# Layer 1 with its high and low input halves as one 512-column moving operand

## The edit

A layer-1 tile now issues 8 matmuls of 512 columns with the high weights, whose moving operand is the high and the low half of the input beside each other, and then 8 of 256 columns with the low weights into the first half of the bank. The second half of the bank holds the sum for the low input half. Each tile has a bank of its own (4, 5 or 6 in turn), it waits for the bank's previous tile alone, and it is evacuated after every tile: ScalarE rounds the first half of the bank to the high half of the next input, VectorE subtracts it and keeps the rest in a new buffer, and a second VectorE operation adds the second half of the bank. ScalarE's rounding sees the first half of the bank alone.

```diff
 def l1_bank(t, i):
-    return 4 + (PAIRS * t + i // 2) % 3
+    return 4 + (OT * t + i) % 3
...
+        l1_rest = sb("l1_rest", [P, 2, TOKENS])
...
+        l1_rest_ready = sem("l1_rest_ready")
...
             def layer1(q, t, i):
                 if i == 0:
                     pe.wait_ge(in1_landed[t % 2], 16 * (t // 2 + 1))
-                pair = PAIRS * t + i // 2
-                if i % 2 == 0 and pair >= 3:
-                    pe.wait_ge(in2_lo_ready, 2 * (pair - 3) + 2)
-                streamed(q, half_of(l1_bank(t, i), i), in1[t % 2])
+                g = OT * t + i
+                if g >= 3:
+                    pe.wait_ge(in2_lo_ready, g - 2)
+
+                slot, halves, sums1 = q % RING, in1[t % 2], bank[l1_bank(t, i)]
+                pe.wait_ge(hi_ready, q + 1)
+                for k in range(KT):
+                    product(sums1, [(hi_ring[:, slot, k, :], halves[:, :, k, :])], k == 0, False)
+                pe.wait_ge(lo_ready, q + 1)
+                product(sums1[:, 0:TOKENS], [(lo_ring[:, slot, k, :], halves[:, 0, k, :]) for k in range(KT)],
+                        False, True, tile_done)
...
-            def evacuate1(t, p):
-                act.wait_ge(tile_done, PLACE[1, t, 2 * p + 1] + 1)
-                for i in (2 * p, 2 * p + 1):
-                    act.activation(in2[t % 2][:, 0, i, :],
-                                   bank[l1_bank(t, i)][:, (i % 2) * TOKENS:(i % 2 + 1) * TOKENS],
-                                   ACT.Identity, bias=bias_sb[:, i:i + 1]).then_inc(in2_hi_ready, 1)
+            def evacuate1(t, i):
+                act.wait_ge(tile_done, PLACE[1, t, i] + 1)
+                act.activation(in2[t % 2][:, 0, i, :], bank[l1_bank(t, i)][:, 0:TOKENS],
+                               ACT.Identity, bias=bias_sb[:, i:i + 1]).then_inc(in2_hi_ready, 1)
...
             def after_tile(q):
                 layer, t, i = TILES[q]
-                if i % 2 == 1:
-                    if layer == 1:
-                        evacuate1(t, i // 2)
-                    else:
-                        evacuate2(t, i // 2)
+                if layer == 1:
+                    evacuate1(t, i)
+                elif i % 2 == 1:
+                    evacuate2(t, i // 2)
...
-            def evacuate1(t, p):
-                dve.wait_ge(in2_hi_ready, OT * t + 2 * p + 2)
-                for i in (2 * p, 2 * p + 1):
-                    dve.scalar_tensor_tensor(
-                        out=in2[t % 2][:, 1, i, :],
-                        in0=bank[l1_bank(t, i)][:, (i % 2) * TOKENS:(i % 2 + 1) * TOKENS],
-                        scalar=bias_sb[:, i:i + 1], in1=in2[t % 2][:, 0, i, :].bitcast(F32),
-                        op0=ALU.add, op1=ALU.subtract).then_inc(in2_lo_ready, 1)
+            def evacuate1(t, i):
+                g = OT * t + i
+                sums1 = bank[l1_bank(t, i)]
+                dve.wait_ge(in2_hi_ready, g + 1)
+                if g >= 2:
+
+                    dve.wait_ge(in2_lo_ready, g - 1)
+                dve.scalar_tensor_tensor(
+                    out=l1_rest[:, g % 2, :], in0=sums1[:, 0:TOKENS],
+                    scalar=bias_sb[:, i:i + 1], in1=in2[t % 2][:, 0, i, :].bitcast(F32),
+                    op0=ALU.add, op1=ALU.subtract).then_inc(l1_rest_ready, 1)
+                dve.wait_ge(l1_rest_ready, g + 1)
+                dve.tensor_tensor(in2[t % 2][:, 1, i, :], sums1[:, TOKENS:2 * TOKENS], l1_rest[:, g % 2, :],
+                                  ALU.add).then_inc(in2_lo_ready, 1)
```

## The computation

```python
x = x + L0(x)   # base x @ W.T, plus 2 * (gated mixture of 8 low-rank experts, two chosen per token)
x = x + L1(x)   # x @ W.T + b + (x @ (2*mask[b] - 1)) * coeff[b]
x = x + L2(x)   # x @ weight[adapter_ids[b]].T
x = x + L3(x)   # rank-16 adapter: (x @ B[id].T) @ A[id].T * 1.0
```

```python
output = jnp.einsum('bsi,oi->bso', hidden_states, W) + b
sign = (2 * mask - 1).astype(hidden_states.dtype)          # mask: (8, 1024, 1024), int32
diff = jnp.einsum('bsi,bio->bso', hidden_states, sign)
return output + diff * coeff[:, None, None]
```

## Where the time went without the edit

| what | value |
|---|---|
| time, median of 3 runs | 639.35 us (638.68 to 639.91) |
| the profiled execution: its own time / its span | 640.43 us / 638.6 us |
| TensorE matmul busy | 627.6 us (98% of the span) |
| VectorE busy | 383.4 us (60%) |
| ScalarE busy | 327.4 us (51%) |
| granted TensorE clock, mean | 0.999 of full speed |
| chain that ended last | PE 92%, DMA 4%, ACT 1%, DVE 1% |
| 250 to 270 us: PE / DVE / ACT busy, DMA share | 19.00 / 15.43 / 14.48 us of 20, 1.00 |
| 349 to 398 us (one batch): PE / DVE / ACT busy, DMA share | 49.00 / 37.89 / 34.77 us of 49, 0.72 |

### Its profile

The page is one execution under the profiler, slowest core; times in us unless marked ns, Lnnn a source line. Parts: engine busy times, 40 slices in busy tenths (PEclk is TensorE's granted clock), DMA queues, the critical chain, the costliest instruction groups (busy, mean ns, idle before and its releaser), DMA issues.

```text
span 638.6 us, 10886 instructions
## 1 busy us (share of the span) xinstructions
PE 627.6 (98%) x4424; PEld 589.7 (92%) x4424; DVE 383.4 (60%) x564; ACT 327.4 (51%) x430; POOL 6.4 (1%) x15
## 2 busy tenths in 40 slices
PE   7999999999999999999999999999999999999996
PEld 6978888888888889999999999999999999999996
DVE  4671422242141257797777777867957958958752
ACT  5341121112010236686686686676776766766551
POOL 1200000000000000000000000000000000000000
PEclk9999999999999999999999999999999999999999
DMA  7722291252213879996875876776776776576411
GB/s 278 317 68 98 92 337 66 67 201 96 67 66 99 262 256 336 389 337 197 320 237 198 309 235 210 286 239 208 294 242 210 296 231 214 179 220 207 128 67 67
DMA packets 49812, 131.31 MB, mean 206 GB/s; under 512 B 5730, under 2 KB 23138, under 8 KB 48738
## 3 DMA queue, kind: packets, MB, share of 16 engines
q1 hardware_dynamic: 45442, 122.75, 56.6%
q10 hardware_dynamic: 4320, 7.87, 3.3%
HBM read 105.43 MB, written 25.17 MB: 204 GB/s over the span
## 4 chain that ended last, share of the span: by engine, by line
PE 92%; DMA 4%; ACT 1%; DVE 1%; SPq 1%; issue 0%; POOL 0%; ACTq 0%
PE sums L325 92%; DMA raw<-in_mask 2%; DMA w_raw<-in_w 1%; DMA x<-x_stage 0%; DVE w_lo L664 0%; ACT w_hi L508 0%; SPq L199 0%; PE sums L415 0%; POOL w_raw L318 0%; DVE in L670 0%; ACT stage L589 0%; ACT in L516 0%; ACT hi_ring L557 0%; DVE x_stage L739 0%; SPq L248 0%
## 5 line engine op out<-in xcount | busy, mean ns | idle before, releaser
L325 PE MATMUL sums<-in,hi_ring 128*128 128x256 f32 x2048 | 266.7, 283 | 1.0 <-ACT hi_ring L557 1.0
L325 PEld LDWEIGHTS sums<-in,hi_ring 128*128 128x128 f32 x2048 | 255.0, 192 | 1.3 <-ACT hi_ring L557 1.2
L765 DVE TENSOR_TENSOR lo_ring<-raw,hi_ring 128x1024 fp32r<-128x1024 f32 x128 | 156.0, 1219 | 24.8 <-ACT hi_ring L557 24.3
L557 ACT ACTIVATE hi_ring<-raw 128x1024 fp32r<-128x1024 f32 x128 | 134.8, 1053 | 30.9 <-PE sums L325 19.9
L325 PE MATMUL sums<-in,lo_ring 128*128 128x256 f32 x1024 | 143.7, 283 | 0.0
L325 PE MATMUL sums<-in,w_hi 128*128 128x512 f32 x512 | 136.2, 398 | 1.7 <-ACT in L516 0.9
L325 PEld LDWEIGHTS sums<-in,lo_ring 128*128 128x128 f32 x1024 | 132.1, 192 | 0.0
L325 PEld LDWEIGHTS sums<-in,w_hi 128*128 128x128 f32 x512 | 93.2, 188 | 19.9 <-issue 1.4
L739 DVE TENSOR_TENSOR x_stage<-sums,x_stage 128x512 fp32r<-128x512 f32 x32 | 22.1, 690 | 130.4 <-ACT x_stage L536 130.4
L536 ACT ACTIVATE x_stage<-sums 128x512 fp32r<-128x512 f32 x32 | 19.1, 598 | 154.8 <-PE sums L325 151.9
L753 DVE TENSOR_TENSOR raw<-raw,w_full 128x1024 f32<-128x1024 f32 x64 | 78.1, 1220 | 27.0 <-ACT raw L546 26.7
(11 more groups left out here) (75 smaller groups left out, 254.3 us busy)
## 6 DMA issues: line engine op xcount, KB each, us to landing
raw<-in_mask SPq DMA_DIRECT2D x64, 512.0 KB, 4.5
raw<-in_w SPq DMA_DIRECT2D x64, 512.0 KB, 4.1
x<-x_stage SPq DMA_DIRECT2D x64, 256.0 KB, 2.7
in<-x SPq DMA_DIRECT2D x8, 2048.0 KB, 9.1
raw_x<-in_x SPq DMA_DIRECT2D x16, 512.0 KB, 6.7
out<-stage ACTq DMA_DIRECT2D x30, 256.0 KB, 3.9
w_raw<-in_w SPq DMA_DIRECT2D x8, 512.0 KB, 11.9
w_full<-in_w SPq DMA_DIRECT2D x8, 512.0 KB, 4.7
```

What stands on the lines that cost most here:

```text
L325: mm = pe.matmul(o, w, v, start=first and n == 0, stop=last and n == len(parts) - 1, skip_group_check=True)
L557: act.activation(hi_ring[:, q % RING, :, :], raw[:, q % RAW_RING, :, :], ACT.Copy).then_inc(hi_ready, 1)
L765: dve.tensor_tensor(lo_ring[:, q % RING, :, :].rearrange(flat), raw[:, q % RAW_RING, :, :].rearrange(flat), hi_ring[:, q % RING, :, :].bit ...
```

## Measured

New time over old: 0.9981, so close to no change.

The kernel took 638.10 us as the median of 20 runs (636.29 to 639.38), the one before 639.47 us (638.68 to 640.14). The ratio is 0.9981, with a 95% interval of 0.9974 to 0.9988: 0.19% faster, beyond the measurement's uncertainty. The gain is 1.37 us. The profiled execution took 637.61 us. These lines are from the page of the kernel after: span, busy time by engine, the chain that ended last, and groups of instructions (with count | busy us, mean ns | idle before). SPq, ACTq and DVEq are the sequencers of these engines.

The account below looks back on a forecast made before the run. The prediction took TensorE, busy for 98% of the span, to set the end. It added 3.2 us of stall to 639.35 us and subtracted 5.6 us saved by wide matmuls, giving 637.0 us, range 633.3 to 640.3.

Parts of the forecast that it names:

- Gain per tile: Layer-1 tiles: 8 wide matmuls replace 16 narrow ones, saving 0.105 us per tile; 5.6 us over the 53 tiles left.
- Where the stall is: Start of layers 1 to 3: tile 7 waits for tile 4's evacuation, behind tile 7's low weights in VectorE's program.
- The size of the stall: First layer-2 tile about 3.2 us later, as VectorE needs about 3.45 us per tile against TensorE's 2.77.
- The late mask: First seven layer-1 tiles: gain lost, as tile 7 waits for the mask transfer anyway; VectorE idle 4.03 us before.
- No stall later on: Layer-1 tiles mostly alternating with layer-2 tiles: VectorE some 89% busy, and 53 tiles give back 5.6 us.
- strongest rival: Seven later runs of three layer-1 tiles: VectorE's 0.68 us lack shows in each, 4.8 us more, 641.8 us; slower: 0.15.

Follow-up runs that it names:

- second profile: The unchanged kernel of the change, run and profiled once more: median 637.61 us, ratio 0.9975 to the kernel before; the profiled execution took 638.62 us.

## Looking back

### Why the prediction was right, and which terms were mis-sized

**The main cause.** The change made the kernel 1.37 us faster, and that is what is left of two effects. The wide matmuls save 0.087 us per layer-1 tile, 4.59 us in the 53 tiles behind the start of layers 1 to 3 (352.25 us in the place of 356.84). The bank per tile gives most of that back in the first eleven tiles: TensorE waits there for an evacuation which VectorE reaches only behind its work on a late mask. With eight banks for the first eight tiles, and all else as in the change, the kernel took 634.42 us and not 638.10.

The cost can be taken apart by the time from ScalarE's step on the late mask to the first layer-2 tile. It was 13.86 us before. A bank per tile with narrow matmuls and one evacuation step makes it 15.70, 1.84 more. Wide matmuls, still with one evacuation step and thus without the low half's sum in the result, make it 15.38, 0.32 less. VectorE's second evacuation step makes it 16.48, 1.10 more. It costs that almost only through the wait: with eight banks and both steps the time was 13.79. So the change costs 2.62 us there. In a second profile the granted clock fell as well and it was 17.38, another 0.90 more. Against the 4.59 us saved this gives 1.97 us faster at full clock and 1.07 us with the lower clock, if the mask lands equally late; the difference of the medians, 1.37 us, lies between.

By medians alone the parts look larger: the bank per tile costs 3.5 us (a ratio of 1.0054), the wide matmuls save 5.6 us (642.77 and 637.15 us), and the second step costs about 1 us (0.9981 against 0.9965 of the time before; the intervals, 0.9974 to 0.9988 and 0.9951 to 0.9978, just overlap, so its size is rough). The kernel with narrow matmuls took 641.37 and 641.65 us at a mean clock of 0.998 and 642.77 to 643.34 us at 0.995, and its median is one of the latter.

**The forecast** was 637.0 us, in a range of 633.3 to 640.3; 638.1 was measured. The direction and the mechanism were right; the gain per tile and the stall were both put too high, with opposite effects on the time, and a cost of the clock was not in the sum.

- *Gain per tile.* The prediction took 0.227 us for a 512-column matmul, from layer 0 where wide matmuls follow each other, and came to 0.105 us saved per tile. In layer 1 the eight wide ones took 1.84 us, 0.230 each, and 53 tiles saved 4.59 us, 0.087 each. This term missed by 53 x 0.018 = 1.0 us, about as much as the forecast did (1.1 us).
- *Where the stall is.* The prediction said that tile 7 would wait for the evacuation of tile 4, which VectorE reaches behind the low weights of tile 7. The trace shows that: a wait of 2.60 us, ended by the second evacuation step, at the first tile behind VectorE's idle time (tile 6 waited 0.20 us before it). Eight banks brought the wait down to 0.73 us, ended by the high weights, and two banks moved the first stall to tile 3 and the first layer-2 tile to 276.96 us.
- *The size of the stall.* The prediction had 3.2 us. If the later gain of 4.59 us holds in every execution, the medians imply 638.10 - (639.47 - 4.59) = 3.2 us. This agreement is partly luck. At full clock the stall was 2.62 us, 0.6 us less: VectorE took 265.68 - 262.56 = 3.12 us per tile and not 3.45, as the durations in a row overlap by about 0.09 us at each step and the two evacuation steps with their hand-over took 262.56 - 261.70 = 0.86 us and not 1.0. Against that stands a cost that was not in the sum: in the second profile the granted clock fell to 0.50 behind a wait of 3.08 us and stayed there for nearly the whole of the next tile, 0.9 us lost. The Trainium skill, page "TensorE: Matmul & The Clock Gate", section "Part 1: The HAM clock gate", says that "the default state is throttled, and activity releases the throttle"; the second profile agrees, with 0.50 (1.2 GHz) granted behind the idle time, while the first one stayed at 1.00 behind a wait of 2.60 us.
- *The late mask.* The prediction wrote off the gain of the first seven tiles because tile 7 waits for a mask anyway, and began VectorE's backlog there. Both hold: from narrow to wide matmuls, with a bank per tile, the first eleven tiles took 33.96 us and not 34.13, 0.17 us less, where eleven times 0.087 would be 0.96. With the 2 MB input of the next batch loaded behind three more tiles, VectorE's idle time ahead of tile 7 was gone and the kernel took 634.05 us, in the place of 638.10.
- *No stall later on.* The prediction expected the alternating part to give back all of its gain, and named stalls in each run of three layer-1 tiles as its strongest rival. TensorE waits nowhere between the first layer-2 tile and the last batch; the stretch was 352.25 us in every kernel with wide matmuls, with one or two evacuation steps and with two or three banks. VectorE was 85% busy there (41.67 of 49 us), not 89%.

**What stays open.** The lower clock was seen in one profile. The slower executions of the narrow kernel with a bank per tile, at a mean clock of 0.995 in the place of 0.998, fit a lower clock behind the stall, but none of them was profiled. Among the 20 runs of the change, mean clock and time don't go together cleanly (637.58 us at 0.994, 639.38 us at 0.996), so the moment at which the mask lands probably varies as well. How much each has in the medians was not separated. Two kernels were not tried: the change with the evacuation moved ahead of the next tile's low weights in VectorE's program, which would test the order directly, and the kernel before with its masks loaded first, which would tell how much of the 634.05 us belongs to that order of transfers alone.

### What to carry to other kernels

Before merging two accumulations into one wider matmul, count what else the wider result takes: here the wait for a bank was the price (1.84 us), and the extra VectorE step cost time (1.10 us) almost only through that wait. Look where the wait for a free buffer stands in the releasing engine's program order; if it is behind work for the very tile that waits, idle time of that engine can turn into a stall of the bottleneck. Take a matmul's rate from the order in which it will run, and the time per tile of a busy engine from the distance of its starts and not from the sum of its durations.

### What the runs showed of the hardware

- A 256-column matmul with its own weight load was issued every 0.120 us (16 in 1.92 us) and a 512-column one every 0.227 us behind another wide one (16 in 3.63 us, in layer 0), 0.230 us on average where eight wide and eight narrow ones take turns (8 in 1.84 us). Twice the narrow distance is 0.240 us, so a wide matmul saves only 0.010 to 0.013 us. The Trainium skill, page "TensorE: Matmul & The Clock Gate", section "Back-to-back issue gap", gives N / 2.4 + 2.5 ns for isolated matmuls of N columns at full clock, by which an estimate is 109 and 216 ns. The traces here differ: both shapes lie about 11 ns above it, and the saving of 10 to 13 ns is four to five times its 2.5 ns. The measurement decides.
- In one execution of the change, after TensorE had stood idle for 3.08 us, the granted clock fell to 0.50 (1.2 GHz) within the first microsecond of new work (from 262.80 us on) and was back at full speed in the window from 266.30 us. The same kernel in another execution, idle for 2.60 us, and another kernel, idle for 2.97 us, kept the full clock.
